# A post-norm attention and expert block on eight cores: a third PSUM buffer for gate and up, and the first expert set between V's last products

## The chip, the cores and the metric

The kernel runs on the eight cores of one Trainium2 chip. The cores share nothing but the inputs: each takes 512 tokens (half of one of four sequences of 1024) through the whole block. The metric is device time in microseconds of the slowest core. A core has TensorE (PE, with its weight loads PEld), VectorE (DVE), ScalarE (ACT), GpSimd (POOL), and SyncE (SP), which here only issues DMAs. Each engine works through its own queue of instructions in order; semaphores tie the queues together.

## What is computed

Cut to what matters (x is 4 x 1024 x 128, 16 heads of 8, 8 experts of 256, two of them taken per token):

```python
qkv = x @ w_qkv;  q, k, v = heads(qkv)
out = softmax(q @ k.T / sqrt(8)) @ v @ w_out
x1 = layernorm(x + out)
weights, indices = top_k(softmax(x1 @ router_w.T), 2)
weights = weights / (weights.sum(-1) + 1e-6)
gate, up = split(x1 @ w13)                 # for every expert
y = (silu(gate) * up) @ w2                 # for every expert
result = layernorm(x1 + sum over the taken experts of weights * y)
```

The experts are computed densely: every token goes through all eight, and a share (the weight, or zero) is multiplied in between gate times up and the down product.

## The kernel before

**Tiling.** A core's 512 tokens are two groups of 256. Attention goes pair of heads by pair of heads (8 pairs in each group, 16 in all), and a pair in four entries of two key tiles, so there are 64 entries. The loop over n stands in each engine's program and sets the order there: PE writes the scores of entry n (`score`, L485, a block of four matmuls), ACT takes their exponential (`exponentiate`, L753), and two entries later PE multiplies by V (`times_v`, L504, tiles of 128x32 of the array). Eight entries ahead, PE also makes whole score rows for DVE's running maximum (`score_max`, L464; the last ones fall in entry 55). Scores and maxima rotate through three PSUM buffers `wide` of two banks each. `psO` is one bank for V's products, `psM` one for all small things (turns, projections, logits), which takes one at a time: each use waits for the reader of the use before (`take_misc`, L528).

**Around the end of attention.** After four entries of a pair, ACT copies its output (`copy_out`, L765); V's first product of the pair after waits for it. After two pairs (a quad), PE turns the output (`turn_out`, L557) and DVE normalises it. The first group's attention is complete half-way, and its later steps are strewn over the second group's entries at fixed n (L1074 to L1078): projection, residual and norm on DVE, then `turn_x1(0)` at n = 58, a copy to `x1T_sb` and a rounding to `x1T_hi` on ACT (L775), the remainder `x1T_lo` on POOL (L425), the router's `route(0)` at 59, ranking and shares on DVE (L945 to L982), `turn_shares(0)` at 62, a copy on ACT (L788). SP then stores the shares to memory and loads them back to all partitions in two DMAs of experts 0 to 1 and 2 to 7 (`spread_shares`, L348), both on one semaphore.

**Idle products.** `idle_products` (L453) multiplies zeros and adds them to `psO`, which changes nothing. In `times_v` two of them stand before V's products of entries from 54 on, except a pair's first.

**Experts.** After the loop, 16 steps f (8 experts for each of two groups): `gate(f)` and `up(f)` (L663, L670), six matmuls each (two blocks of three products of high and low parts), into `psB[f % 2]`; ACT takes the silu of gate (L824), DVE multiplies up in (L1011) and the share two steps later (L1017); four steps later PE adds the down product to y (`down`, L675). The first group's y and the second's lie in the two banks of `wide[2]`. Between the steps stands the second group's chain: turn of the last quad, turn of the attention (`turn_att(1)`, L564), projection, residual and norm, `turn_x1(1)` in step 5, `route(1)` in step 6, `turn_shares(1)` in step 7. At the end, y is copied (`copy_y`, L830), turned, normalised and stored. PE enters the steps with four waits:

```python
            pe.wait_ge(exp_done, ENTRIES)
            pe.wait_ge(w_split, NX)
            pe.wait_ge(max_done, ENTRIES)
            pe.wait_ge(ident_rounded, 1)
```

Of the kernel before, what the change touches and what calls it, by code (L numbers as in the profile page):

```python
# [22 lines left out]
ALU = mybir.AluOpType  # L23
# [4 lines left out]
P = 128  # L28
# [42 lines left out]
PBUF = 4  # L71
IDLE_AGAIN, IDLE_LAST = ENTRIES - AHEAD - LAG, 2
VCOLS = 32

NX, NI = 8, 256
TAKEN = 2
BLOCKS = NI // P
# [84 lines left out]
def post_ln_block(nc, head_rows, xT, xres, w_qkv, w_out, router_t, w13, w2, out):  # L162
    share_scratch = nc.dram_tensor("share_scratch", (GROUPS, NX * GT, P), F32).ap()

    with ExitStack() as ctx:
# [77 lines left out]
        psM = bank("psM")  # L243
        psB = wide[0:2]
        psY = [wide[2][:, g * BANK:g * BANK + G] for g in range(GROUPS)]
        y_turned_in = [[psM[:, t * P:(t + 1) * P] for t in range(GT)], [psO[:, 0:P], wide[0][:, 0:P]]]

# [26 lines left out]
        shares_copied, shares_stored = sem("shares_copied"), sem("shares_stored")  # L274
        shares_in = [sem(f"shares_in{g}") for g in range(GROUPS)]
        dve_step = sem("dve_step")
# [47 lines left out]
        def _(sp):  # L324
# [23 lines left out]
            def spread_shares(g):  # L348

                sp.wait_ge(shares_copied, g + 1)  # L350
                sp.dma_start(share_scratch[g], shares_sb[:, :]).then_inc(shares_stored, 16)
                sp.wait_ge(shares_stored, (g + 1) * 16)
                for first, last in ((0, 2), (2, NX)):
                    row = share_scratch[g:g + 1, first * GT:last * GT, :].rearrange("o r p -> o (r p)")
                    sp.dma_start(share_in[:, g, first:last, :].rearrange("p e t -> p (e t)"),
                                 row.to_broadcast([P, (last - first) * G])).then_inc(shares_in[g], 16)

# [83 lines left out]
        def _(pe):  # L441
# [62 lines left out]
            def times_v(n):  # L504

                pg, j = divmod(n, PER_PAIR)
                pair = pg % PAIRS
                pe.wait_ge(exp_done, n + 1)
                if j == 0:

                    need(pe, out_copied, pg)
                elif n < IDLE_UNTIL:
                    idle_products(IDLE_MORE, psO[:, pg % 2 * P:(pg % 2 + 1) * P], adds=True)
                elif n >= IDLE_AGAIN:
                    idle_products(IDLE_LAST, psO[:, pg % 2 * P:(pg % 2 + 1) * P], adds=True)
# [100 lines left out]


            for n in range(-AHEAD, ENTRIES + LAG):
                if 0 <= n < ENTRIES:
# [12 lines left out]
                for pg in pair_turned_at(n):  # L632
                    if pg == 0:
                        pe.wait_ge(ident_ready, 1)
                    turn_max(pg)
                if n > PER_QUAD and n % PER_QUAD == TURN_OUT and n < ENTRIES:
                    turn_out(n // PER_QUAD - 1)
# [8 lines left out]
                if n == AT_SHARES:  # L646
                    turn_shares(0)

            def three_passes(target, high, low, high_t, low_t):
                nc.tensor.matmul(target, high, high_t, start=True, stop=False)  # L650
                nc.tensor.matmul(target, high, low_t, start=False, stop=False)  # L651
                return nc.tensor.matmul(target, low, high_t, start=False, stop=True)  # L652

            def gate_or_up(f, which):
                g, e = divmod(f, NX)
                tokens = x1T_hi[:, g, :], x1T_lo[:, g, :]
                for blk in range(BLOCKS):
                    cols = slice(which * NI + blk * P, which * NI + (blk + 1) * P)
                    at = which * BANK + blk * G
                    last = three_passes(psB[f % 2][:, at:at + G], w13_hi[:, e, cols], w13_lo[:, e, cols], *tokens)  # L660
                return last

            def gate(f):  # L663
                if f % NX == 0:
                    pe.wait_ge(x1T_split, f // NX + 1)

                need(pe, silu_done, f - 1)
                gate_or_up(f, 0).then_inc(gate_ready, 1)

            def up(f):  # L670

                need(pe, up_used, f - 1)
                gate_or_up(f, 1).then_inc(up_ready, 1)

            def down(f):  # L675

                g, e = divmod(f, NX)
                y_bank = psY[g]
                if e == 0:
                    nc.tensor.matmul(y_bank, ident_r[:, :], x1T_hi[:, g, :], start=True, stop=False)  # L680
                    nc.tensor.matmul(y_bank, ident_r[:, :], x1T_lo[:, g, :], start=False, stop=False)
                pe.wait_ge(h_done, f + 1)
                for blk in range(BLOCKS):
                    last = nc.tensor.matmul(y_bank, w2_sb[:, e, blk, :], hT[:, f % HBUF, blk, :], start=False,  # L684
                                            stop=(f in (NX - 1, STEPS - 2) and blk == BLOCKS - 1))
                last.then_inc(y_ready, 1)

            pe.wait_ge(exp_done, ENTRIES)
            pe.wait_ge(w_split, NX)
            pe.wait_ge(max_done, ENTRIES)  # L690
            pe.wait_ge(ident_rounded, 1)
            for f in range(STEPS + DLAG - 1):
                if f < STEPS:
                    gate(f)
                if f == 0:
                    turn_out(QUADS - 1)
                if f == 1:
                    turn_att(1)
                if f == 5:
                    turn_x1(1)  # L700
                if f == 6:
                    route(1)
                if f < STEPS:
                    up(f)
                if f == 1:
                    project_out(1)
                if f >= DLAG:
                    down(f - DLAG)
                if f == NX - 1:
                    turn_shares(1)  # L710
                if f == NX + 5:
                    turn_y()
# [3 lines left out]
        def _(act):  # L716
# [78 lines left out]
            for n in range(-AHEAD, ENTRIES):  # L795
# [18 lines left out]
                if n == AT_TURN:  # L814
                    copy_attT(0)
                if n == AT_X1:
                    copy_x1T(0)
                if n == AT_ROUTE:
                    router_exps(0)
                if n == AT_SHARES:  # L820
                    copy_shares(0)
            copy_out(PGS - 1)

            def silu(f):  # L824
                act.wait_ge(gate_ready, f + 1)

                need(act, h_done, f - SILUS + 1)
                nc.scalar.activation(silu_sb[:, f % SILUS].rearrange("p b t -> p (b t)"), psB[f % 2][:, 0:BANK], ACT.Silu).then_inc(silu_done, 1)  # L828

# [5 lines left out]
            for f in range(STEPS):  # L835
                silu(f)
                if f == 0:
# [12 lines left out]
        def _(dve):  # L850
# [94 lines left out]
            def rank_logits(g):  # L945
# [9 lines left out]
                last.then_inc(ranked_ready, 1)  # L955

            def mark_taken(g):

# [25 lines left out]
            for n in range(-AHEAD, ENTRIES):  # L984
                m = n + AHEAD
                if m < ENTRIES:
# [3 lines left out]
                    if m % UNITS == UNITS - 1:  # L990
                        join_max(m // UNITS)
                if n > PER_QUAD and n % PER_QUAD == TURN_OUT:
                    normalize(n // PER_QUAD - 1)
# [7 lines left out]
                if n == AT_PROJECT + 2 + GT:  # L1001
                    add_eps(0)
                if n == AT_X1 - 2:
                    inverse_root(0)
                    norm1(0)
                if n == AT_ROUTE:
                    rank_logits(0)
                    mark_taken(0)
                    share(0)

            def up_times(f):  # L1011
# [3 lines left out]
                nc.vector.tensor_tensor(silu, psB[f % 2][:, BANK:2 * BANK].rearrange("p (b t) -> p b t", b=BLOCKS), silu, ALU.mult).then_inc(up_used, 1)  # L1015

            def share_times(f):  # L1017
                g, e = divmod(f, NX)
                if e == 0:
                    dve.wait_ge(shares_in[g], 2 * 16)  # L1020
                dve.wait_ge(up_used, f + 1)
# [53 lines left out]
AT_PROJECT = AT_TURN + 1  # L1075
AT_X1 = ENTRIES - AHEAD + 2
AT_ROUTE = AT_X1 + 1
AT_SHARES = AT_X1 + 4  # L1078

# [36 lines left out]
```

## Time and profile before

| | |
|---|---|
| three runs, us | 158.73, 158.79, 161.12 (median 158.79) |
| profiled execution, us | 158.76 |
| its span on the slowest core, us | 156.9 (the cores: 155.9 to 156.9) |
| mean granted PE clock | 0.993 to 0.996 of 2.4 GHz |
| PE busy | 143.9 us, 92% |
| DVE busy | 119.2 us, 76% |
| ACT busy | 100.5 us, 64% |
| POOL busy | 25.7 us, 16% |

The span runs from the first to the last instruction of the slowest core; the execution's time has 1.9 us more around it. Busy shares are means over stages: until about 98 us DVE's maxima, ACT's exponentials and PE go side by side, from 112 us on PE does the experts. Matmuls on PE overlap, so a row's own duration is longer than its distance to the next row, and distances between starts are what PE's work costs. Times of a row are from the span's start.

### The profile page before, as it was taken

Reading aid. Unit: us, or ns where it says so; the run is one execution under the profiler, and the core shown is the slowest. Engines: PE = TensorE matmul, PEld = TensorE weight load, DVE = VectorE, ACT = ScalarE, POOL = GpSimd, SP = SyncE. Lnnn points to the kernel's source line nnn. Section 1 sums busy time; section 2 is a strip of 40 time slices with the busy share of each in tenths; the row PEclk is TensorE's granted clock in tenths of the full one; section 3 lists DMA queues with packets and bytes.
Section 4 is the critical chain, followed back from the end, with each engine's and each line's share of the span. In section 5 each row is a group of like instructions: output and inputs, shape, how many; then the busy total and the mean of one; then the engine's idle time right before and its main releaser. Section 6 shows DMA issues by size and latency. Waiting matters only on the chain.

```text
span 156.9 us, 4343 instructions; the slowest of 8 cores (155.9 to 156.9 us)
## 1 busy us (share of the span) xinstructions
PE 143.9 (92%) x1810; PEld 99.9 (64%) x1810; DVE 119.2 (76%) x212; ACT 100.5 (64%) x151; POOL 25.7 (16%) x36
## 2 busy tenths in 40 slices
PE   0888979999999999999999999999999999999960
PEld 0322646666565556665656665666799999999950
DVE  4069989898989989989999999624179895386763
ACT  3335467888988889888888888888643673323100
POOL 8914500320331233030000001010001100001010
PEclk9999999999999999999999999999999999999998
DMA  3551448443163300000000000000170001700000
GB/s 101 153 131 39 95 118 175 97 138 103 38 156 100 105 3 4 1 1 5 4 1 5 0 7 1 5 0 4 26 242 6 2 0 32 242 0 0 0 33 33
DMA packets 6290, 8.64 MB, mean 55 GB/s; under 512 B 992, under 2 KB 3776, under 8 KB 6272
## 3 DMA queue, kind: packets, MB, share of 16 engines
q1 hardware_dynamic: 5888, 7.99, 18.8%
q10 hardware_dynamic: 384, 0.40, 1.0%
q8 instruction: 14, 0.23, 0.6%
q14 instruction: 4, 0.03, 0.1%
HBM read 6.30 MB, written 0.28 MB: 42 GB/s over the span
## 4 chain that ended last, share of the span: by engine, by line
PE 74%; issue 9%; ACT 6%; DMA 4%; DVE 3%; POOL 1%; POOLq 0%; DVEq 0%; ACTq 0%
PE psO L520 21%; PE wide L500 13%; PE wide L481 9%; PE wide L684 5%; PE wide L650 4%; PE wide L652 4%; PE wide L651 4%; ACT probs L757 4%; PE psO L456 3%; DMA w_qk_sb<-w_qkv 2%; PE psM L561 2%; DMA KX<-k_parts 2%; PE psM L555 1%; PE psO L446 1%; PE psM L446 1%
## 5 line engine op out<-in xcount | busy, mean ns | idle before, releaser
L868 DVE TENSOR_REDUCE maxima<-wide 128x2 f32<-128x1024 f32 x64 | 77.6, 1222 | 6.1 <-PE wide L481 5.0
L757 ACT ACTIVATE probs<-wide 128x1024 f32<-128x1024 f32 x64 | 65.4, 1021 | 11.5 <-PE wide L500 9.6
L520 PE MATMUL psO<-probs,VX 128*32 128x128 f32 x1024 | 41.2, 279 | 0.2
L481 PE MATMUL wide<-KX,QX 32*128 32x512 f32 x128 | 31.7, 493 | 2.5 <-DVE KX L858 1.2
L520 PEld LDWEIGHTS psO<-probs,VX 128*32 128x32 f32 x1024 | 24.1, 109 | 13.0 <-issue 10.5
L500 PE MATMUL wide<-QX,KX 32*128 32x256 f32 x256 | 32.1, 328 | 0.0
L500 PEld LDWEIGHTS wide<-QX,KX 32*128 32x128 f32 x256 | 18.9, 183 | 10.8 <-issue 8.6
L828 ACT ACTIVATE silu_sb<-wide 128x512 f32<-128x512 f32 x16 | 9.6, 598 | 18.4 <-PE wide L652 18.4
L650 PE MATMUL wide<-x1T_hi,w_hi 128*128 128x256 f32 x64 | 20.4, 319 | 0.0
L652 PE MATMUL wide<-x1T_hi,w_lo 128*128 128x256 f32 x64 | 18.1, 283 | 0.0
L651 PE MATMUL wide<-x1T_lo,w_hi 128*128 128x256 f32 x64 | 18.1, 283 | 0.0
L481 PEld LDWEIGHTS wide<-KX,QX 32*128 32x128 f32 x128 | 11.8, 181 | 8.9 <-DVE KX L858 2.9
L417 POOL TENSOR_TENSOR w_lo<-w_in,w_hi 128x512 fp32r<-128x512 f32 x8 | 10.2, 1273 | 40.4 <-ACT w_hi L751 40.4
L1015 DVE TENSOR_TENSOR silu_sb<-wide,silu_sb 128x512 f32<-128x512 f32 x16 | 11.0, 689 | 7.2 <-PE wide L652 5.8
L684 PE MATMUL wide<-hT,w_sb 128*128 128x256 f32 x60 | 14.9, 379 | 0.0
L423 POOL TENSOR_TENSOR var<-moment,minus_half 128x2 f32<-128x2 f32 x4 | 2.8, 696 | 66.3 <-DVE moment L916 66.3
L1024 DVE TENSOR_TENSOR hT<-silu_sb,share_in 128x512 f32<-128x512 f32 x16 | 11.1, 706 | 2.0 <-DMA share_in<-share_scratch 2.0
L650 PEld LDWEIGHTS wide<-x1T_hi,w_hi 128*128 128x128 f32 x64 | 12.2, 191 | 0.5 <-issue 0.2
L651 PEld LDWEIGHTS wide<-x1T_lo,w_hi 128*128 128x128 f32 x64 | 12.2, 191 | 0.2
L652 PEld LDWEIGHTS wide<-x1T_hi,w_lo 128*128 128x128 f32 x64 | 12.2, 190 | 0.0
L684 PEld LDWEIGHTS wide<-hT,w_sb 128*128 128x128 f32 x60 | 10.5, 190 | 1.0
L446 PE MATMUL psO<-xT_sb,w_rows_sb 128*128 128x512 f32 x2 | 2.1, 1140 | 4.7 <-ACT w_rows_sb L725 4.7
(119 smaller groups left out, 115.0 us busy)
## 6 DMA issues: line engine op xcount, KB each, us to landing
w_in<-w SPq DMA_DIRECT2D x8, 256.0 KB, 3.1
share_in<-share_scratch SPq DMA_DIRECT2D x2, 768.0 KB, 6.6
w_sb<-w SPq DMA_DIRECT2D x8, 128.0 KB, 3.9
KX<-k_parts SPq DMA_DIRECT2D x3, 256.0 KB, 4.4
xT_sb<-xT SPq DMA_DIRECT2D x2, 256.0 KB, 3.4
share_in<-share_scratch SPq DMA_DIRECT2D x2, 256.0 KB, 4.9
QX<-q_parts SPq DMA_DIRECT2D x3, 128.0 KB, 2.4
KX<-k_parts ACTq DMA_DIRECT2D x2, 128.0 KB, 2.6
```

The costliest lines, as they stand in the source:

```text
L417: nc.gpsimd.tensor_tensor(w13_lo[:, e, :], w13_in[:, e % WBUF, :], w13_hi[:, e, :].bitcast(F32), ALU.subtract).then_inc(w_split, 1)
L481: last = nc.tensor.matmul(target[:, head * BANK:(head + 1) * BANK], QX[rows, at, token:token + P], KX[rows, at, half * BANK:(half + 1) * B ...
L500: last = nc.tensor.matmul(target[:, head * BANK + k * G:head * BANK + (k + 1) * G], KX[rows, at, keys], QX[rows, at, g * G:(g + 1) * G], s ...
L520: last = nc.tensor.matmul(psO[at:at + VCOLS, pg % 2 * P:(pg % 2 + 1) * P], VX[:, j * KT + k, 2 * pair + head, :], probs[:, n % PBUF, head ...
L650: nc.tensor.matmul(target, high, high_t, start=True, stop=False)
L651: nc.tensor.matmul(target, high, low_t, start=False, stop=False)
L652: return nc.tensor.matmul(target, low, high_t, start=False, stop=True)
L684: last = nc.tensor.matmul(y_bank, w2_sb[:, e, blk, :], hT[:, f % HBUF, blk, :], start=False, stop=(f in (NX - 1, STEPS - 2) and blk == BLO ...
L757: nc.scalar.activation(probs[:, n % PBUF].rearrange("p h t -> p (h t)"), wide[buffer_of("scores", n)][:, :], ACT.Exp, scale=SCALE).then_in ...
L868: nc.vector.tensor_reduce(maxima[:, pg % 2, half, :, tile], wide[buffer_of("maxima", m)][:, :].rearrange("p (h k) -> p h k", h=2), AX_X, A ...
L1015: nc.vector.tensor_tensor(silu, psB[f % 2][:, BANK:2 * BANK].rearrange("p (b t) -> p b t", b=BLOCKS), silu, ALU.mult).then_inc(up_used, 1)
L1024: nc.vector.tensor_tensor(hT[:, f % HBUF], silu_sb[:, f % SILUS], share_in[:, g, e, :].unsqueeze(1).to_broadcast([P, BLOCKS, G]), ALU.mult ...
```

## The change

- **Buffers.** `psB` is now all three `wide` buffers (in the order in which the last three entries leave them), gate and up of step f use `psB[f % 3]`; both groups' y lie in the two halves of `psO`. The second group's first down product waits for the copy of the first group's y, and that copy stands one silu earlier on ACT.
- **First expert.** `gate(0)` moves into the attention loop, behind V's products of entry 61, and `up(0)` behind those of entry 62. Their waits move with them. The turn of the last quad, of the attention and the projection keep an order between the steps that begins behind `gate(1)`.
- **Idle products** end before entry 60.
- **Silu table.** An activation of one column directly after the last exponential makes ACT load the table there.
- **First router chain.** `turn_x1(0)`, `route(0)` and `turn_shares(0)` move one n earlier (57, 58, 61); the turn of the seventh quad moves from n = 61 to 60. The copies of the turned tokens (two) and shares (one) of the first group go from ACT to DVE.
- **Shares' semaphores.** Each of the two loads has its own.

The diff, cut to its core (`three_passes`, `gate_or_up`, `gate`, `up` and `down` also stand ahead of the loop now, where they were behind it):

```diff
-IDLE_AGAIN, IDLE_LAST = ENTRIES - AHEAD - LAG, 2
+IDLE_AGAIN, IDLE_END, IDLE_LAST = ENTRIES - AHEAD - LAG, ENTRIES - 4, 2
+FIRST_SHARES = 2
...
-        psB = wide[0:2]
-        psY = [wide[2][:, g * BANK:g * BANK + G] for g in range(GROUPS)]
-        y_turned_in = [[psM[:, t * P:(t + 1) * P] for t in range(GT)], [psO[:, 0:P], wide[0][:, 0:P]]]
+        psB = [wide[buffer_of("scores", ENTRIES - BUFFERS + i)] for i in range(BUFFERS)]
+        psY = [psO[:, g * G:(g + 1) * G] for g in range(GROUPS)]
+        y_turned_in = [[psM[:, t * P:(t + 1) * P] for t in range(GT)], [psB[(STEPS - 3 + t) % BUFFERS][:, 0:P] for t in range(GT)]]
...
-        shares_in = [sem(f"shares_in{g}") for g in range(GROUPS)]
+        shares_in = [[sem(f"shares_in{g}_{piece}") for piece in range(2)] for g in range(GROUPS)]
...
-                elif n >= IDLE_AGAIN:
+                elif IDLE_AGAIN <= n < IDLE_END:
...
             def gate(f):
                 if f % NX == 0:
                     pe.wait_ge(x1T_split, f // NX + 1)
+                if f == 0:
+                    pe.wait_ge(w_split, NX)
+                    pe.wait_ge(max_done, ENTRIES)
+                    pe.wait_ge(ident_rounded, 1)
+                if f < BUFFERS:
+                    pe.wait_ge(exp_done, ENTRIES - BUFFERS + 1 + f)
...
-                need(pe, silu_done, f - 1)
+                need(pe, silu_done, f - BUFFERS + 1)
...
             def down(f):
...
                 if e == 0:
+                    need(pe, y_copied, g)
...
-                if n > PER_QUAD and n % PER_QUAD == TURN_OUT and n < ENTRIES:
+                if PER_QUAD < n < ENTRIES - PER_QUAD and n % PER_QUAD == TURN_OUT or n == LAST_TURN:
                     turn_out(n // PER_QUAD - 1)
...
+                if n == ENTRIES - 1:
+                    gate(0)
+                if n == ENTRIES:
+                    up(0)
+
+            for f in range(1, STEPS + DLAG - 1):
                 if f < STEPS:
                     gate(f)
-                if f == 0:
+                if f == 1:
                     turn_out(QUADS - 1)
-                if f == 1:
-                    turn_att(1)
+                if f == 2:
+                    project_out(1)
...
                 if f == 1:
-                    project_out(1)
+                    turn_att(1)
...
-                if n == AT_X1:
-                    copy_x1T(0)
                 if n == AT_ROUTE:
                     router_exps(0)
-                if n == AT_SHARES:
-                    copy_shares(0)
+            nc.scalar.activation(unread[:, :], zero_sb[:, 0:1], ACT.Silu)
             copy_out(PGS - 1)
...
-                if f == NX + 4:
+                if f == NX + 3:
                     copy_y(0)
...
+            def keep_x1T():
+                dve.wait_ge(x1_turned, 1)
+                nc.vector.tensor_copy(x1T_sb[:, :], psM[:, 0:G]).then_inc(x1T_ready, 1)
+                dve.wait_ge(x1T_ready, 1)
+                nc.vector.tensor_copy(x1T_hi[:, 0, :], x1T_sb[:, :]).then_inc(x1T_high, 1)
+
+            def keep_shares():
+                dve.wait_ge(shares_turned, 1)
+                nc.vector.tensor_copy(shares_sb[:, :], psM[0:NX * GT, 0:P]).then_inc(shares_copied, 1)
...
-                if e == 0:
-                    dve.wait_ge(shares_in[g], 2 * 16)
+                if e in (0, FIRST_SHARES):
+                    dve.wait_ge(shares_in[g][0 if e == 0 else 1], 16)
...
-AT_X1 = ENTRIES - AHEAD + 2
+AT_X1 = ENTRIES - AHEAD + 1
 AT_ROUTE = AT_X1 + 1
+LAST_TURN = AT_X1 + 3
```

What this makes of the order on PE, from the turn of the first group's tokens (`x_sb`) on. Scores write `wide` from `QX,KX`, V's products write `psO` from `probs,VX`, the idle products read `zero_sb`, and the last two turns are those of the seventh quad (`oT_sb`) and the shares. Before:

```order
L584 MATMUL psM<-ident,x_sb 128x128 x2
L500 MATMUL wide<-QX,KX 128x256 x4
L456 MATMUL psO<-zero_sb 128x128 x2
L520 MATMUL psO<-probs,VX 32x128 x8
L590 MATMUL psM<-router_sb,x1T_sb 128x8 x2
...
L561 MATMUL psM<-ident,oT_sb 128x128 x2
L500 MATMUL wide<-QX,KX 128x256 x4
L520 MATMUL psO<-probs,VX 32x128 x8
L596 MATMUL psM<-ident,shares 128x128
```

After:

```order
L585 MATMUL psM<-ident,x_sb 128x128 x2
L501 MATMUL wide<-QX,KX 128x256 x4
L521 MATMUL psO<-probs,VX 32x128 x8
L591 MATMUL psM<-router_sb,x1T_sb 128x8 x2
...
L562 MATMUL psM<-ident,oT_sb 128x128 x2
L501 MATMUL wide<-QX,KX 128x256 x4
L457 MATMUL psO<-zero_sb 128x128 x2
L521 MATMUL psO<-probs,VX 32x128 x8
L597 MATMUL psM<-ident,shares 128x128
```

The turn of the tokens now stands ahead of the scores of entry 58 (no idle products follow: entry 56 is a pair's first); the turn of the quad stands ahead of the scores of entry 61, no longer of 62.

The end of V's products on PE. `L650` to `L652` before, `L620` to `L622` after, are the three products of a block of gate or up. Before:

```order
L500 MATMUL wide<-QX,KX 128x256 x4
L456 MATMUL psO<-zero_sb 128x128 x2
L520 MATMUL psO<-probs,VX 32x128 x8
L456 MATMUL psO<-zero_sb 128x128 x2
L520 MATMUL psO<-probs,VX 32x128 x8
L456 MATMUL psO<-zero_sb 128x128 x2
L520 MATMUL psO<-probs,VX 32x128 x8
L650 MATMUL wide<-x1T_hi,w_hi 128x256
```

After (gate and up of expert 0 each have their second block of three left out):

```order
L501 MATMUL wide<-QX,KX 128x256 x4
L521 MATMUL psO<-probs,VX 32x128 x8
L620 MATMUL wide<-x1T_hi,w_hi 128x256
L621 MATMUL wide<-x1T_lo,w_hi 128x256
L622 MATMUL wide<-x1T_hi,w_lo 128x256
...
L521 MATMUL psO<-probs,VX 32x128 x8
L620 MATMUL wide<-x1T_hi,w_hi 128x256
...
L521 MATMUL psO<-probs,VX 32x128 x8
L620 MATMUL wide<-x1T_hi,w_hi 128x256
```

Three idle visits are gone; six matmuls of gate stand between the products of entries 61 and 62, six of up between those of 62 and 63.

ACT from the last exponentials on (`oT_sb` is a pair's output copy). Before:

```order
L757 ACTIVATE probs<-wide 128x1024
L791 COPY shares_sb<-psM 16x128
L757 ACTIVATE probs<-wide 128x1024
L768 COPY oT_sb<-psO 128x128
L828 ACT_TABLE_LOAD
L828 ACTIVATE silu_sb<-wide 128x512
```

After:

```order
L765 ACTIVATE probs<-wide 128x1024 x2
L826 ACT_TABLE_LOAD
L826 ACTIVATE unread<-zero_sb 128x1
L776 COPY oT_sb<-psO 128x128
L833 ACTIVATE silu_sb<-wide 128x512 x2
```

The table load moved from behind the last pair's output copy to ahead of it, and the shares' copy left the queue.

## Rows read from the trace of the kernel before

**Rows 1.** Busy time in two stretches; the columns stand in the first row.

```profile
core 2: us, PE busy (x) PEld busy (x) DVE busy (x) ACT busy (x) POOL busy (x), PEclk, DMA share, GB/s
56.00:98.00 42.00, 41.71 (x685) 25.40 (x681) 39.49 (x52) 35.41 (x51) 4.52 (x4) 1.00 0.01 3
112.00:146.00 34.00, 34.00 (x252) 32.72 (x251) 23.96 (x64) 14.58 (x25) 2.12 (x3) 1.00 0.21 63
```

**Rows 2.** Order of time on PE, end of attention: start us, us, instructions merged.

```profile
101.30 0.50 PE L500 MATMUL wide<-QX,KX 32*128 32x256 f32 x4
101.95 0.64 PE L520 MATMUL psO<-probs,VX 128*32 128x128 f32 x16
...
107.11 0.44 PE L561 MATMUL psM<-ident,oT_sb 128*128 128x128 f32 x2
107.48 0.50 PE L500 MATMUL wide<-QX,KX 32*128 32x256 f32 x4
108.05 0.64 PE L520 MATMUL psO<-probs,VX 128*32 128x128 f32 x16
...
108.88 0.50 PE L500 MATMUL wide<-QX,KX 32*128 32x256 f32 x4
109.31 0.29 PE L456 MATMUL psO<-zero_sb 128*128 128x128 bf16 x2
109.53 0.65 PE L520 MATMUL psO<-probs,VX 128*32 128x128 f32 x16
110.10 0.29 PE L456 MATMUL psO<-zero_sb 128*128 128x128 bf16 x2
...
111.11 0.64 PE L520 MATMUL psO<-probs,VX 128*32 128x128 f32 x16
111.69 0.39 PE L650 MATMUL wide<-x1T_hi,w_hi 128*128 128x256 f32 x1
111.91 0.28 PE L651 MATMUL wide<-x1T_lo,w_hi 128*128 128x256 f32 x1
112.03 0.28 PE L652 MATMUL wide<-x1T_hi,w_lo 128*128 128x256 f32 x1
...
112.50 0.38 PE L561 MATMUL psM<-ident,oT_sb 128*128 128x128 f32 x2
112.64 0.36 PE L650 MATMUL wide<-x1T_hi,w_hi 128*128 128x256 f32 x1
```

**Rows 3.** Order of time on ACT, end of attention and the first y copy.

```profile
101.54 0.26 ACT L768 COPY oT_sb<-psO 128x128 f32<-128x128 f32 x1
...
107.64 0.27 ACT L768 COPY oT_sb<-psO 128x128 f32<-128x128 f32 x1 [0.19 <-PE psM L561]
...
109.42 1.02 ACT L757 ACTIVATE probs<-wide 128x1024 f32<-128x1024 f32 x1 [0.18 <-PE wide L500]
...
112.11 1.28 ACT L828 ACT_TABLE_LOAD   x1
...
139.24 0.37 ACT L833 COPY yT_sb<-wide 128x256 f32<-128x256 f32 x1
```

**Rows 4.** Order of time on PE, expert stage.

```profile
120.10 1.02 PE L684 MATMUL wide<-hT,w_sb 128*128 128x256 f32 x4
...
121.68 0.38 PE L584 MATMUL psM<-ident,x_sb 128*128 128x128 f32 x2
...
136.96 1.03 PE L684 MATMUL wide<-hT,w_sb 128*128 128x256 f32 x4
...
139.26 0.28 PE L680 MATMUL wide<-x1T_hi,ident_r 128*128 128x256 f32 x1
```

**Rows 5.** Order of time on DVE, from the first router's ranking on.

```profile
104.77 0.25 DVE L949 MAX8 ranked<-psM 128x8 f32<-128x8 f32 x2 [4.05 <-PE psM L590]
...
116.09 0.41 DVE L931 TENSOR_TENSOR res_sb<-psM,xres_sb 128x256 f32<-128x256 f32 x1
...
118.36 0.69 DVE L1024 TENSOR_TENSOR hT<-silu_sb,share_in 128x512 f32<-128x512 f32 x1 [0.24 <-DMA share_in<-share_scratch]
...
120.14 0.60 DVE L941 TENSOR_SCALAR x_sb<-res_sb,moment,var 128x128 f32<-128x128 f32 x2
```

More of the change, by code:

```diff
@@ L352, in spread_shares @@
                 sp.wait_ge(shares_stored, (g + 1) * 16)
-                for first, last in ((0, 2), (2, NX)):
+                for piece, (first, last) in enumerate(((0, FIRST_SHARES), (FIRST_SHARES, NX))):
                     row = share_scratch[g:g + 1, first * GT:last * GT, :].rearrange("o r p -> o (r p)")
                     sp.dma_start(share_in[:, g, first:last, :].rearrange("p e t -> p (e t)"),
-                                 row.to_broadcast([P, (last - first) * G])).then_inc(shares_in[g], 16)
+                                 row.to_broadcast([P, (last - first) * G])).then_inc(shares_in[g][piece], 16)
             sp.wait_ge(kx_cleared, 1)
@@ L615, in last_down, with three_passes, gate_or_up, gate @@
                     nc.tensor.matmul(y_turned_in[1][t], yT_sb[:, t * P:(t + 1) * P], ident[:, :], start=False, stop=True).then_inc(y_turned, 1)
+            def three_passes(target, high, low, high_t, low_t):
+                nc.tensor.matmul(target, high, high_t, start=True, stop=False)
+                nc.tensor.matmul(target, high, low_t, start=False, stop=False)
+                return nc.tensor.matmul(target, low, high_t, start=False, stop=True)
+            def gate_or_up(f, which):
+                g, e = divmod(f, NX)
+                tokens = x1T_hi[:, g, :], x1T_lo[:, g, :]
+                for blk in range(BLOCKS):
+                    cols = slice(which * NI + blk * P, which * NI + (blk + 1) * P)
+                    at = which * BANK + blk * G
+                    last = three_passes(psB[f % BUFFERS][:, at:at + G], w13_hi[:, e, cols], w13_lo[:, e, cols], *tokens)
+                return last
+            def gate(f):
+                if f % NX == 0:
+                    pe.wait_ge(x1T_split, f // NX + 1)
+                if f == 0:
[5 more added lines that the diff above has]
+                need(pe, silu_done, f - BUFFERS + 1)
+                gate_or_up(f, 0).then_inc(gate_ready, 1)
+            def up(f):
+                need(pe, up_used, f - BUFFERS + 1)
+                gate_or_up(f, 1).then_inc(up_ready, 1)
+            def down(f):
+                g, e = divmod(f, NX)
+                y_bank = psY[g]
+                if e == 0:
+                    need(pe, y_copied, g)
+                    nc.tensor.matmul(y_bank, ident_r[:, :], x1T_hi[:, g, :], start=True, stop=False)
+                    nc.tensor.matmul(y_bank, ident_r[:, :], x1T_lo[:, g, :], start=False, stop=False)
+                pe.wait_ge(h_done, f + 1)
+                for blk in range(BLOCKS):
+                    last = nc.tensor.matmul(y_bank, w2_sb[:, e, blk, :], hT[:, f % HBUF, blk, :], start=False,
+                                            stop=(f in (NX - 1, STEPS - 2) and blk == BLOCKS - 1))
+                last.then_inc(y_ready, 1)
             for n in range(-AHEAD, ENTRIES + LAG):
@@ L647, in _ @@
                     turn_shares(0)
[L649 to L661, printed above, removed]
@@ L663, in gate @@
-            def gate(f):
-                if f % NX == 0:
-                    pe.wait_ge(x1T_split, f // NX + 1)
-                need(pe, silu_done, f - 1)
[L668 to L678, printed above, removed]
-                if e == 0:
[L680 to L686, printed above, removed]
@@ L827, in silu @@
                 need(act, h_done, f - SILUS + 1)
-                nc.scalar.activation(silu_sb[:, f % SILUS].rearrange("p b t -> p (b t)"), psB[f % 2][:, 0:BANK], ACT.Silu).then_inc(silu_done, 1)
+                nc.scalar.activation(silu_sb[:, f % SILUS].rearrange("p b t -> p (b t)"), psB[f % BUFFERS][:, 0:BANK], ACT.Silu).then_inc(silu_done, 1)
             def copy_y(g):
@@ L836, in _ @@
                 silu(f)
-                if f == 0:
+                if f == 1:
                     copy_attT(1)
@@ L991, in _ @@
                         join_max(m // UNITS)
-                if n > PER_QUAD and n % PER_QUAD == TURN_OUT:
+                if PER_QUAD < n < ENTRIES - PER_QUAD and n % PER_QUAD == TURN_OUT:
                     normalize(n // PER_QUAD - 1)
@@ L1002, in _ @@
                     add_eps(0)
-                if n == AT_X1 - 2:
+                if n == AT_X1 - 1:
                     inverse_root(0)
                     norm1(0)
+                if n == AT_X1:
+                    keep_x1T()
                 if n == AT_ROUTE:
@@ L1009, in _ @@
                     share(0)
+                if n == LAST_TURN:
+                    normalize(n // PER_QUAD - 1)
+                if n == AT_SHARES:
+                    keep_shares()
             def up_times(f):
@@ L1014, in up_times @@
                 silu = silu_sb[:, f % SILUS]
-                nc.vector.tensor_tensor(silu, psB[f % 2][:, BANK:2 * BANK].rearrange("p (b t) -> p b t", b=BLOCKS), silu, ALU.mult).then_inc(up_used, 1)
+                nc.vector.tensor_tensor(silu, psB[f % BUFFERS][:, BANK:2 * BANK].rearrange("p (b t) -> p b t", b=BLOCKS), silu, ALU.mult).then_inc(up_used, 1)
             def share_times(f):
                 g, e = divmod(f, NX)
-                if e == 0:
-                    dve.wait_ge(shares_in[g], 2 * 16)
+                if e in (0, FIRST_SHARES):
+                    dve.wait_ge(shares_in[g][0 if e == 0 else 1], 16)
                 dve.wait_ge(up_used, f + 1)
```

5 lines of the change are left out of this document (removed).

## The prediction

> **What bounds the kernel now.** I read the stretches table first, because the change touches only the end of attention and what follows it. In the 34 us from 112 to 146, TensorE (PE) is busy for 34.00 us at a granted clock of 1.00, which is its 2.4 GHz level, while ACT works 14.58 and DVE 23.96 [rows 1]. So the expert stage is a queue of PE work: a result that another engine has ready earlier there is worth nothing unless PE had been waiting for it, and it never was.
>
> The end of attention comes next, in the order of time on PE [rows 2]. A score block lasts 0.43 us (108.88 to 109.31) and V's products of one entry 0.57 (109.53 to 110.10). Between these, PE stands still in two places. Score 58 starts at 101.30 and so ends at 101.73, but the following products start at 101.95: 0.22 us, until ACT's copy of the former pair's output (101.54 + 0.26) is seen [rows 3]. Score 62 ends at 107.48 + 0.43 = 107.91 and the products start at 108.05: 0.14 us, again for such a copy (107.64 + 0.27), which itself sat 0.19 behind the turn of the quad before it, issued on PE at 107.11. Everything else there is PE work, part of it the idle products on zeros (109.31, 110.10 and one between 110.10 and 111.11).
>
> **What the change removes.** *Idle products.* The new upper bound (entry 60) drops the visits in entries 61, 62 and 63. One costs 109.53 - 109.31 = 0.22 us [rows 2], and PE has real work queued behind each, so all of it comes back: 3 x 0.22 = **-0.66**. They were there for PE's clock; from 56 to 98 us the kernel runs without any, and the granted clock is 1.00 [rows 1]. With gate and up in their place PE is never emptier than there. I price the clock at nothing and keep it as a rival.
>
> *The two waits.* With the first turn of tokens one entry earlier, its 0.37 us (a visit like 107.11 to 107.48 [rows 2]) now lie ahead of score 58, which then ends near 102.10, after the copy (101.80): the 0.22 goes. The turn of the seventh quad (the wait's cause at 107.91) moves an entry ahead, so that the copy of pair 14 waits for its own products and exponential alone. Counting on from 101.30 with the durations above, PE is ready for the products of entry 60 at 107.93 and the copy ends about 107.82; with some 0.14 from its end to PE's start (107.91 to 108.05 before) 0.03 remains. Both together: **-0.33**, with 0 for the second wait at the worst and -0.36 at the best.
>
> **What it adds.** *Two visits.* Gate and up of expert 0 cost PE the same 6 x 0.12 us (111.91 to 112.03 [rows 2]) wherever they stand. New is that PE leaves the 128x32 tiles of V's products and comes back, twice more. Going in shows in a row: the first gate matmul takes 111.69 to 111.91, 0.10 over the 0.12. Coming back from such a product shows nowhere; lower bound 0, so 0.10 a visit. Upper bound: two transposes take 0.37 between products and scores (107.11 to 107.48) but 0.14 among the experts' matmuls (112.50 to 112.64): 0.23 a visit. I take 0.17, between them, since the entry is like one and the exit unknown: **+0.34**, ends 0.20 and 0.46. The Trainium skill's page "TensorEngine Tiling (Array Packing)" (Tiling Modes, Key Properties) speaks against this part: a change of tiling mode, not of the tile alone, drains the engine. The trace agrees for the entry (0.10); charging the exit the same makes 0.40 for both visits and the sum -0.59.
>
> *A wait on y.* Both groups' y now lie in one bank, so the second group's first product waits until ACT has copied the first group's. Before, that copy ran at 139.24 to 139.61, and the product at 139.26 [rows 3, 4]: left where it was, it would cost 0.35. It is moved ahead of one silu and then needs only the last down product of the group (136.96 + 1.03 = 137.99), so it ends near 138.4, 0.8 us in time. I count 0, at worst 0.35. The Trainium skill's "PSUM — Partial Sum Buffer" (Terms) gives the reason for the wait: a matmul that starts an accumulation clears the written marks of its whole bank. No run here shows that.
>
> **What it moves at no price.** The silu table (1.28 us at 112.11 [rows 3]) now loads after the last exponential, which ended at 109.42 + 1.02 = 110.44 and comes no later now; so it is in by 111.8, while PE does gate, products and up. Before, it delayed only silu 0, which PE's gate 2 needed later still; with three buffers PE asks for it one expert later again. Two-buffer waits cost nothing in a stretch where PE is busy 34.00 of 34, so a third gains nothing. Token and share copies on DVE: nearest row 0.41 for 128x256 from PSUM [rows 5], so the first is ready about 102.2, and the router's products come at 102.67; DVE idled 4.05 us there. Were that cover gone, up to 0.4 would show. Splitting the shares' semaphore frees the 0.24 us DVE waited before the first share product at 118.36; but this ended at 119.05 and PE's down came at 120.10 [rows 4], so nothing on PE.
>
> **Sum.** -0.66 - 0.33 + 0.34 = -0.65. The profiled execution took 158.76 us, its span and what lies around it, against a median of 158.79: **158.1 us**. With the best ends -0.66 - 0.36 + 0.20 = -0.82, with the worst of waits and visits -0.66 - 0.22 + 0.46 = -0.42: 157.9 to 158.3 for this case.
>
> **Rivals.** *Nothing gained.* If leaving and re-entering V's tiles costs 0.50 a visit, (0.66 + 0.33) / 2, the gain is gone: 158.8. For it: no row has the exit, and y's wait could add up to 0.35. Against it: the dearest visit seen has 0.23.
>
> *Slower: the second group's chain.* V's last products end before at 111.69 [rows 2]; now two visits of 0.72 + 0.17 stand ahead of them, so they end at 111.69 - 0.99 + 1.78 = 112.48, 0.8 later, while PE comes to the turn of the second group's tokens 0.65 earlier, at 121.03 instead of 121.68 [rows 4]. Before, the tokens were normalised at 120.14 + 0.60 = 120.74 [rows 5], 9.05 us after V's last products. At 9.05 again they come at 121.53: PE waits 0.50 and the gain shrinks to 0.15 (158.6); beyond 9.20 us the kernel is slower, one for one. If the pair's last copy finds itself behind the table load in full, 1.28 more, the stall is 1.78 and the time 158.76 - 0.65 + 1.78 = 159.9. Against it: the projection now stands one half expert (0.72) nearer to V's products; DVE loses its 0.24 wait; the load is in by 111.8, ahead of those products. I reckon the tokens at 120.1 to 120.8, in time.
>
> *The clock.* If PE's clock fell to 1.2 GHz when the zeros are gone, each matmul of the stretch would take twice its time: 5 us of work would add 5 (163). Against it stand the 42 us without idle products at 1.00 [rows 1].
>
> *More gain.* Three copies leave ACT's queue among the last exponentials. If PE's blocks there hide as much waiting again as the 0.33 that the rows show, it is 157.8. Against it: PE's rows add up without a gap but the two above.
>
> **How the numbers follow.** Forecast 0.62, nothing gained 0.18, the slower chain 0.12 (nearly all under 160), the clock 0.03, more gain 0.05. The time is the forecast's. The range, 157.5 to 159.0, takes in the forecast, no gain, more gain and the mild end of the chain; it leaves out its worse part and the clock, with some share for terms mis-sized in either direction. Two per cent, 3.2 us, is about what a measurement of this kernel tells from no change: faster by more would need five times the sum (0.02); slower by more is the clock and the far end of the chain (0.04); within it 0.94.
>
> **What would show it.** Idle products gone after entry 60, and PE without a gap from score 58 to the last down. Between the last products of V, gate and up at about 0.89 a visit; 1.2 or more is the first rival. The turn of the second group's tokens on PE with nothing idle before it: right; an idle there after DVE's normalisation: the second rival. The granted clock at 1.00 from 100 to 146. Wrong altogether would be a time that moves by over a microsecond with these rows unchanged.

## The result, and the profile after

The changed kernel takes **158.40 us** (median of 7 runs, 158.05 to 158.46) against 158.79 before; the ratio is 0.9969, with a 95% interval of 0.9960 to 0.9978. Run again beside the experiments it had 0.9967 (0.9955 to 0.9978). The kernel is about 0.5 us faster; 0.65 was forecast. A few executions take over 1.5% longer than the others of their kernel (the 161.12 before is one), and all ratios here leave these out.

The slowest core differs between executions (core 2 before, core 6 after), and its first 100 us vary by some tenths, so the change is best read in one stretch that lies in every execution: on PE, from the turn of the last pair's maxima to the turn of the second group's tokens. The row that opens it before, on PE in order of time:

```profile
99.88 0.27 PE L555 MATMUL psM<-ident,row_max 128*4 128x128 f32 x1
```

It ends at 121.68 [rows 4]: 121.68 - 99.88 = 21.80 us, on each of the eight cores to 0.01. After, the same view (score blocks are L501 now, V's products L521, gate and up L620 to L622, turns L556, L562, L570, L585, the projection L578, the first product of a group's y L657):

```profile
100.24 0.27 PE L556 MATMUL psM<-ident,row_max 128*4 128x128 f32 x1
...
102.04 0.50 PE L501 MATMUL wide<-QX,KX 32*128 32x256 f32 x4
102.47 0.64 PE L521 MATMUL psO<-probs,VX 128*32 128x128 f32 x16
...
107.88 0.50 PE L501 MATMUL wide<-QX,KX 32*128 32x256 f32 x4
108.31 0.65 PE L521 MATMUL psO<-probs,VX 128*32 128x128 f32 x16
...
109.89 0.38 PE L620 MATMUL wide<-x1T_hi,w_hi 128*128 128x256 f32 x1
110.11 0.28 PE L621 MATMUL wide<-x1T_lo,w_hi 128*128 128x256 f32 x1
...
110.58 0.28 PE L622 MATMUL wide<-x1T_hi,w_lo 128*128 128x256 f32 x1
110.79 0.65 PE L521 MATMUL psO<-probs,VX 128*32 128x128 f32 x16
111.36 0.39 PE L620 MATMUL wide<-x1T_hi,w_hi 128*128 128x256 f32 x1
...
112.27 0.64 PE L521 MATMUL psO<-probs,VX 128*32 128x128 f32 x16
...
113.66 0.38 PE L562 MATMUL psM<-ident,oT_sb 128*128 128x128 f32 x2
113.80 0.36 PE L620 MATMUL wide<-x1T_hi,w_hi 128*128 128x256 f32 x1
114.00 0.28 PE L621 MATMUL wide<-x1T_lo,w_hi 128*128 128x256 f32 x1
...
114.48 0.28 PE L622 MATMUL wide<-x1T_hi,w_lo 128*128 128x256 f32 x1
114.70 0.41 PE L570 MATMUL psM<-ident,att_sb 128*128 128x128 f32 x2
...
115.55 0.28 PE L622 MATMUL wide<-x1T_hi,w_lo 128*128 128x256 f32 x1
115.67 0.62 PE L578 MATMUL psM<-wout_sb,attT_sb 128*128 128x128 f32 x4
116.04 0.36 PE L620 MATMUL wide<-x1T_hi,w_hi 128*128 128x256 f32 x1
...
121.53 0.38 PE L585 MATMUL psM<-ident,x_sb 128*128 128x128 f32 x2
...
139.12 0.28 PE L657 MATMUL psO<-x1T_hi,ident_r 128*128 128x256 f32 x1
```

From 100.24 to 121.53 it is 21.29, and 21.28 or 21.29 on every core: **0.52 us less**. What answers to [rows 2]: score 58 starts at 102.04 and its products 0.43 later, score 62 at 107.88 and its products 0.43 later; both waits are gone to the last hundredth. Gate 0 takes from 109.89 to 110.79, up 0 from 111.36 to 112.27: 0.90 and 0.91 a visit, 0.18 and 0.19 over six times 0.12. The way in costs 0.22 for the first matmul where 0.12 is usual, the way out 0.21 after the last one (110.58 to 110.79).

The stretch that answers to the second of [rows 1] shows the same clock and the same full PE:

```profile
core 6: us, PE busy (x) PEld busy (x) DVE busy (x) ACT busy (x) POOL busy (x), PEclk, DMA share, GB/s
112.00:146.00 34.00, 34.00 (x261) 32.28 (x261) 23.78 (x64) 13.64 (x25) 2.13 (x3) 1.00 0.22 63
```

ACT after [rows 3]: the table load, the last output copy, silus 0 and 1, the copy of the turned attention and that of the first group's y:

```profile
110.47 1.28 ACT L826 ACT_TABLE_LOAD   x1
...
112.98 0.27 ACT L776 COPY oT_sb<-psO 128x128 f32<-128x128 f32 x1 [1.01 <-PE psO L521]
113.15 1.31 ACT L833 ACTIVATE silu_sb<-wide 128x512 f32<-128x512 f32 x2
115.15 0.38 ACT L781 COPY attT_sb<-psM 128x256 f32<-128x256 f32 x1 [0.68 <-PE psM L570]
...
137.88 0.37 ACT L838 COPY yT_sb<-psO 128x256 f32<-128x256 f32 x1 [0.99 <-PE psO L661]
```

DVE after [rows 5]: the last normalisation of the attention and the tokens of the second group.

```profile
114.33 0.23 DVE L904 TENSOR_TENSOR att_sb<-psM,inv_sum 128x64 f32<-128x64 f32 x1
...
120.05 0.60 DVE L946 TENSOR_SCALAR x_sb<-res_sb,moment,var 128x128 f32<-128x128 f32 x2
```

### The profile page after: what moved, and what is told of

The parts are those of the page before. It is cut to its first block, busy times and chain, and to the rows that moved or that the text cites. A ratio compares the mean times of both kernels' runs of the same rounds, so it can differ in the third digit from the quotient of the medians.

```text
span 156.7 us, 4333 instructions; the slowest of 8 cores (155.6 to 156.7 us)
## 1 busy us (share of the span) xinstructions
PE 144.6 (92%) x1804; PEld 99.9 (64%) x1804; DVE 120.1 (77%) x215; ACT 99.9 (64%) x149; POOL 25.7 (16%) x36
## 4 chain that ended last, share of the span: by engine, by line
PE 75%; issue 9%; ACT 5%; DMA 4%; DVE 3%; POOL 1%; POOLq 0%; DVEq 0%; ACTq 0%
PE psO L521 21%; PE wide L501 13%; PE wide L482 9%; PE psO L661 5%; PE wide L620 5%; PE wide L622 4%; PE wide L621 4%; ACT probs L765 4%; PE psO L457 3%; DMA w_qk_sb<-w_qkv 2%; PE psM L562 2%; DMA KX<-k_parts 2%; PE psM L556 1%; PE psO L447 1%; PE wide L447 1%
## 5 line engine op out<-in xcount | busy, mean ns | idle before, releaser
L521 PE MATMUL psO<-probs,VX 128*32 128x128 f32 x1024 | 41.2, 279 | 0.0
L521 PEld LDWEIGHTS psO<-probs,VX 128*32 128x32 f32 x1024 | 24.1, 109 | 12.8 <-issue 10.6
L501 PE MATMUL wide<-QX,KX 32*128 32x256 f32 x256 | 32.0, 328 | 0.0
L501 PEld LDWEIGHTS wide<-QX,KX 32*128 32x128 f32 x256 | 18.9, 183 | 10.8 <-issue 8.7
L620 PE MATMUL wide<-x1T_hi,w_hi 128*128 128x256 f32 x64 | 20.6, 322 | 0.0
L622 PE MATMUL wide<-x1T_hi,w_lo 128*128 128x256 f32 x64 | 18.1, 283 | 0.0
L661 PE MATMUL psO<-hT,w_sb 128*128 128x256 f32 x60 | 14.9, 378 | 0.0
L620 PEld LDWEIGHTS wide<-x1T_hi,w_hi 128*128 128x128 f32 x64 | 12.2, 190 | 0.9 <-issue 0.6
L622 PEld LDWEIGHTS wide<-x1T_hi,w_lo 128*128 128x128 f32 x64 | 12.2, 190 | 0.0
L661 PEld LDWEIGHTS psO<-hT,w_sb 128*128 128x128 f32 x60 | 10.5, 190 | 1.0
```

The lines of the kernel that those rows point to most:

```text
L501: last = nc.tensor.matmul(target[:, head * BANK + k * G:head * BANK + (k + 1) * G], KX[rows, at, keys], QX[rows, at, g * G:(g + 1) * G], s ...
```

## The experiments

None of these kernels leaves out any of the computation. "The stretch" is the one above: 21.80 before, 21.28 with the change. Ratios are to the kernel before, on the same chip.

**Idle products alone.** The kernel before, with one line changed:

```diff
-                elif n >= IDLE_AGAIN:
+                elif IDLE_AGAIN <= n < ENTRIES - 4:
```

> The kernel before, with only the idle products of entries 61 to 63 taken out. Theory (PE's queue is the sum of its pieces): three visits of 0.22 us go, -0.66; but nothing stands between V's last products now, so those of entry 63 meet the last exponential (109.42 + 1.02 = 110.44 us in the trace before, seen some 0.15 later) and wait about 0.15: -0.5, so about 158.3. Rival (the zeros only filled time in which PE would have waited): 158.8, no change. Rival clock: granted clock under 1.00 between 109 and 125 us and a time over 159.

Measured: 158.16 us, ratio 0.9961 (0.9947 to 0.9976); the stretch is 21.17, that is -0.63. On PE the last three entries' products now stand in one row:

```profile
109.25 1.83 PE L520 MATMUL psO<-probs,VX 128*32 128x128 f32 x48
111.02 0.39 PE L650 MATMUL wide<-x1T_hi,w_hi 128*128 128x256 f32 x1
```

From 109.25 to 111.02 it is 1.77 us for three times 0.57, which leaves 0.06 for the wait for the last exponential, not 0.15. The zeros cost PE their 0.22 a visit; the rival that they filled waiting time is out. The granted clock is 1.00 in every 4 or 5 us from 96 to 125, so the clock rival is out too.

**The router's step alone.** The kernel before with the new `AT_X1` and `LAST_TURN`, and with the calls that follow from them; copies on ACT, idle products and experts as before.

```diff
-AT_X1 = ENTRIES - AHEAD + 2
+AT_X1 = ENTRIES - AHEAD + 1
 AT_ROUTE = AT_X1 + 1
+LAST_TURN = AT_X1 + 3
```

> The kernel before, with only the first router chain and the seventh quad's turn a step earlier (the copies stay on ACT, the idle products and the experts as before). Theory: the two waits of PE for ACT's output copies (0.22 and 0.14 us) go, -0.33 to -0.36, about 158.45; the products of entries 56 and 60 start 0.43 us after their scores' start. Rival (the waits only move, since with its copies ACT is the slower one there): 158.8.

Measured: 158.45 us, ratio 0.9979 (0.9970 to 0.9988); the stretch is 21.45, -0.36. Scores 58 and 62 and the products behind them:

```profile
101.68 0.50 PE L500 MATMUL wide<-QX,KX 32*128 32x256 f32 x4
102.11 0.64 PE L520 MATMUL psO<-probs,VX 128*32 128x128 f32 x16
...
107.52 0.50 PE L500 MATMUL wide<-QX,KX 32*128 32x256 f32 x4
107.96 0.65 PE L520 MATMUL psO<-probs,VX 128*32 128x128 f32 x16
```

0.43 and 0.44 us: both waits of PE for ACT are gone, with the copies still on ACT. The rival that they would only move is out.

**The first expert behind the loop again, without the early table load.**

```diff
-                if n == ENTRIES - 1:
-                    gate(0)
-                if n == ENTRIES:
-                    up(0)
-            for f in range(1, STEPS + DLAG - 1):
+            for f in range(STEPS + DLAG - 1):
...
-            nc.scalar.activation(unread[:, :], zero_sb[:, 0:1], ACT.Silu)
```

with the turns, the projection and the copy of the turned attention at the steps of the kernel before.

> The changed kernel with the first expert's gate and up behind the loop again, the second group's chain in the order of the kernel before, and no early load of the silu table. Theory (the insertion only adds two visits to the array's other tiling, 0.18 us each, and 0.10 to 0.14 of waiting behind a later normalisation): these 0.5 go, a wait of about 0.15 for the last exponential comes: 158.40 - 0.35 = about 158.05, faster than the change. Rival (the insertion is what gains, since gate and up cover the wait for the last exponentials): 158.8 or more, slower than the change.

Measured: 157.74 us, ratio 0.9937 (0.9924 to 0.9949), clear of the change's interval; the stretch is 20.84, 0.44 less than with the change.

```profile
108.93 1.83 PE L521 MATMUL psO<-probs,VX 128*32 128x128 f32 x48
110.70 0.39 PE L620 MATMUL wide<-x1T_hi,w_hi 128*128 128x256 f32 x1
```

V's products take 108.93 to 110.70, again 1.77: the wait for the last exponential that the inserted expert could cover is 0.06. So the insertion, with the early load and the order of the chain that go with it, costs PE 0.44 net, that is about 0.50 less the 0.06 that it covers.

**The table load alone taken out of the change.**

```diff
-            nc.scalar.activation(unread[:, :], zero_sb[:, 0:1], ACT.Silu)
```

> The changed kernel without the activation that loads the silu table early. The prediction priced the early load at nothing: by it 158.4. Rival (the copy of the second group's turned attention stands behind two silus now, and these behind a load of 1.28 us that starts only after the last output copy): the copy ends near 116.25 in place of 115.53 us, PE waits some 0.7 us ahead of the projection, and the time is about 159.1.

Measured: 158.74 us, ratio 0.9994 (0.9984 to 1.0003); the stretch is 21.68, 0.40 more than with the change. On ACT and, below it, on PE (the last matmul of gate 2, the projection, the first of up 2):

```profile
113.07 1.28 ACT L832 ACT_TABLE_LOAD   x1
...
115.34 0.38 ACT L781 COPY attT_sb<-psM 128x256 f32<-128x256 f32 x1
```

```profile
115.34 0.28 PE L622 MATMUL wide<-x1T_hi,w_lo 128*128 128x256 f32 x1
115.77 0.71 PE L578 MATMUL psM<-wout_sb,attT_sb 128*128 128x128 f32 x4
116.24 0.36 PE L620 MATMUL wide<-x1T_hi,w_hi 128*128 128x256 f32 x1
```

The copy of the turned attention ends at 115.72, and the projection starts 0.43 after the last matmul of gate 2 instead of 0.12 (115.55 to 115.67 with the change): 0.31 of waiting. The projection itself then takes 0.47 instead of 0.37, which makes up the 0.40. Without the early load the new order is dearer, as the rival says, but its 0.7 was too much: counted from the start of the stretch (100.05 here, 100.24 with the change), the copy ends 0.38 later than with the change and not 0.72.

**The first expert behind the loop, the table load kept.**

> The changed kernel with the first expert behind the loop again, but the early load of the silu table kept. Theory (the load is only free behind the inserted products): V's last products end before the load does, the last pair's output copy waits behind it, and the turn of the last quad comes some 0.45 us later than without the load: 157.74 + 0.45 = about 158.2. Rival (the load is free wherever ACT has nothing else): 157.74.

Measured: 158.11 us, ratio 0.9966 (0.9952 to 0.9980); the stretch is 21.23, 0.39 more than without the load. ACT, then PE:

```profile
110.14 1.28 ACT L822 ACT_TABLE_LOAD   x1
...
111.54 0.25 ACT L772 COPY oT_sb<-psO 128x128 f32<-128x128 f32 x1
```

```profile
110.75 0.39 PE L620 MATMUL wide<-x1T_hi,w_hi 128*128 128x256 f32 x1
...
111.94 0.41 PE L562 MATMUL psM<-ident,oT_sb 128*128 128x128 f32 x2 [0.21 <-ACT oT_sb L772]
```

The load runs to 111.42, while V's last products ended at 110.75; the output copy starts at 111.54 and PE waits for it ahead of the turn. The same load is worth 0.40 with the insertion and costs 0.39 without it.

**Two buffers instead of three.** `psB` cut to the first two buffers, `f % 2` and waits one step nearer.

> The changed kernel with gate and up in two PSUM buffers instead of three, all else as in the change. The prediction priced the third buffer at nothing, since PE never waited for a buffer in the experts: by it 158.40, and 21.28 us on PE from the turn of the last pair's maxima to the turn of the second group's tokens, as with the change. Rival (the first expert between V's last products needs the third buffer, since gate 2 would wait for silu 0): 0.2 us or more longer in that stretch, 158.6 or more.

Measured: 158.27 us, ratio 0.9970 (0.9959 to 0.9981), the stretch 21.28. The third buffer is worth nothing here.

**Copies back on ACT.** `copy_x1T(0)` and `copy_shares(0)` in ACT's loop, `keep_x1T` and `keep_shares` out of DVE's.

> The changed kernel with the first group's token and share copies on ACT, as before the change. Theory (PE is what counts there and ACT had 2 us to spare among the last exponentials): 158.40, the stretch stays 21.28. Rival (the copies delay exponentials on which PE's products then wait): 0.2 to 0.5 us longer, 158.6 to 158.9.

Measured: 158.34 us, ratio 0.9973 (0.9963 to 0.9983), the stretch 21.28. The move to DVE is worth nothing, and with it falls the rival "more gain", which counted on these copies.

**The copy of y where it was.**

```diff
-                if f == NX + 3:
+                if f == NX + 4:
                     copy_y(0)
```

> The changed kernel with the copy of the first group's y behind silu 12 again, where it stood before. The prediction gives 0.35 us for this; counted on in the changed kernel's trace the copy would end near 139.47 us and the second group's first product start near 139.6 in place of 139.12: 0.35 to 0.5 us more, 158.75 to 158.9. Rival (one later product of 0.1 us is caught up by PE behind it): 158.40.

Measured: 158.68 us, ratio 0.9998 (0.9986 to 1.0009), 0.003 above the change's, or some 0.5 us. The stretch, which lies before, is unchanged at 21.28. ACT, then PE:

```profile
138.37 0.60 ACT L833 ACTIVATE silu_sb<-wide 128x512 f32<-128x512 f32 x1 [1.70 <-PE wide L622]
138.87 0.37 ACT L838 COPY yT_sb<-psO 128x256 f32<-128x256 f32 x1
```

```profile
138.77 0.28 PE L622 MATMUL wide<-x1T_hi,w_lo 128*128 128x256 f32 x1
139.29 0.39 PE L657 MATMUL psO<-x1T_hi,ident_r 128*128 128x256 f32 x1 [0.23 <-ACT yT_sb L838]
139.51 0.28 PE L658 MATMUL psO<-x1T_lo,ident_r 128*128 128x256 f32 x1
```

The second group's first product starts 0.52 after the matmul ahead of it instead of 0.12: 0.40 of waiting for the copy. It then takes 0.22 to the next one instead of 0.12, so the whole is 0.50, as in the time: nothing behind it catches up. From 112 to 146 us PE counts as busy for 33.77 us in this run.

**No idle products at all in the last entries.**

```diff
-                elif IDLE_AGAIN <= n < IDLE_END:
+                elif n < 0:
```

> The changed kernel with the other five visits of idle products (entries 54, 55, 57, 58, 59) taken out as well. Theory (each is 0.22 us of PE's queue): up to -1.1 us while ACT keeps up; ACT needs 1.04 us an exponential against 1.00 of PE's score and products, with some 2 us of ACT idle in the stretch, so between -0.5 and -1.1: 157.3 to 157.9. Rival (ACT or the router's chain on DVE is next, and PE waits where the zeros stood): 158.3. Rival clock: a granted clock under 1.00 between 100 and 125 us and a time over 158.4.

Measured: 157.54 us, ratio 0.9923 (0.9910 to 0.9936). The stretch, in which four of the five visits lay, is 20.65: of 4 x 0.22 = 0.88 PE kept 0.63. The granted clock stays 1.00 in every 4 us from 96 to 120. What came back is seen at two places, 0.07 at score 58 (0.50 to its products) and the rest at score 62:

```profile
106.58 0.50 PE L501 MATMUL wide<-QX,KX 32*128 32x256 f32 x4
107.19 0.64 PE L521 MATMUL psO<-probs,VX 128*32 128x128 f32 x16
```

0.61 to the products, 0.18 over the block's 0.43: PE meets ACT's output copy again.

**The two together**: no insertion, no early load, no late idle products.

> The changed kernel with the first expert behind the loop again, no early table load, and none of the late idle products: the two best readings so far together. Theory (pieces of PE's queue add up): against the changed kernel 0.44 us go with the insertion and 0.85 with the five visits, but PE, further ahead, meets the last exponential and gives back 0.1 to 0.15: about 157.1 to 157.2. Rival (both gains are the same waiting, taken twice): 157.5 to 157.7, no better than either alone.

Measured: **157.06 us**, ratio 0.9899 (0.9884 to 0.9915), faster than the change, run beside it (0.9967), and than the kernel without the insertion. From the kernel without late idle products the ratios alone hardly part it (0.9910 to 0.9936), but the stretch does: 20.17 is 0.48 below that kernel and 0.67 below the one without insertion.

Score 62's wait is still there: 0.60 to its products (106.98 to 107.58), 0.17 over the block.

**The changed kernel again**, on the same chip as these two.

> The changed kernel as it is, beside the other two on one chip: 158.3 to 158.4, and 21.28 us in the stretch on PE. It is here so that the versions without the insertion are compared with it and not only with the kernel before.

Measured: 158.14 us, ratio 0.9967 (0.9955 to 0.9978), the stretch 21.28.

## Why the prediction was right, and where it was off

The sum was -0.65, the stretch shows -0.52, the ratio -0.5 us. That is inside the -0.42 to -0.82 of the prediction's own ends, though 158.40 lies a little above the 158.3 that it made of them. The stated range says less, since it also holds a kernel that gains nothing; what speaks for the prediction are its terms. It took 2% for what a measurement tells from no change, but the ratio's interval, 0.9960 to 0.9978, tells 0.3%. Step by step:

- **PE is the bound.** Right: each experiment's time moves as its stretch does (the late copy of y costs behind the stretch), and what changed only buffers or other engines' queues (two buffers, copies on ACT) moved nothing. But "34.00 of 34" does not show that PE never waited. A matmul's row lasts 0.28 where the next one starts 0.12 later, so a wait of up to 0.16 leaves no trace in the busy time. With the change the same 34.00 holds a wait of 0.10 (below), and with the late copy of y 33.77 stands for a wait of 0.40.
- **Idle products, -0.66.** Right: -0.63 alone, with 0.06 of waiting in their place. The clock held without them, and without the other five as well; that rival is out.
- **The two waits, -0.33.** Right: -0.36, the best end.
- **Two visits, +0.34.** Right: 0.18 + 0.19 = 0.37. The part that no row had shown, the way out, is 0.09, close to the 0.10 of the way in. The rival "nothing gained" needed 0.50 a visit and falls. That these costs come from a change of tiling is not shown for the way in: the first gate matmul behind the turns of the last quad takes 0.20 too (113.80 to 114.00), on the same 128x128 tile. The way out speaks for it more, 0.21 into V's products against 0.12 into the projection, which stays on 128x128. The Trainium skill's "TensorEngine Tiling (Array Packing)" (Tiling Modes, Key Properties) says that a change of tiling mode drains the engine. The rows agree so far: the first gate matmul behind V's products takes 0.22, as does the first product behind a full stop of PE (139.29 to 139.51 with the late copy of y). No run here sets the tiling alone apart.
- **The wait on y, 0 and 0.35 if the copy stayed.** Right: the copy ends at 138.25, the product comes at 139.12. Left behind silu 12 the wait is 0.40, and 0.10 more goes into the product behind it. That cleared marks are the reason for the wait is not shown and hardly fits: the first group's sums are complete before the second group's first product, so only the copy that reads them is at stake. No run here has this order without the wait.
- **The slower chain.** The tokens of the second group were normalised at 120.65 and PE came for them at 121.53, 0.88 in hand: the rival didn't come true where it was looked for. But this is **the step that was off**. The prediction counted it in favour of the change that the projection stands a half expert nearer to V's products, and looked for lateness only at the turn of the tokens. The chain's first link was closer: between the turn of the last quad and that of the attention PE had two half experts of work before, and now has one, up 1. The quad's turn starts at 113.66, DVE's normalisation ends at 114.33 + 0.23 = 114.56, and the turn of the attention starts at 114.70, 0.14 later (as PE's start behind a copy of ACT in the prediction) and 0.22 after the last matmul of up 1 (114.48), not 0.12. Without the insertion and the early load, where the two half experts are back, it starts 0.11 after the matmul ahead. These 0.10, and 0.03 in the turn and the matmul behind it, are the 0.13 between -0.65 (-0.66 - 0.36 + 0.37, by the measured terms) and -0.52.
- **The table load at no price.** The sum was not touched, but the reason was wrong, so this term came out by luck. The prediction looked at the old order, where the load delays only silu 0. In the new order the copy of the turned attention stands behind silus 0 and 1, so a late load would hold up the projection: the early load is worth 0.40 there, and without the insertion it costs 0.39. The cost that it takes away is one that the same change brings in.
- **Third buffer, DVE copies, at nothing.** Right, both measured. The two semaphores for the shares were not tried alone; PE did not wait for shares, before or after.

So the change is two gains of 1.02 us and an insertion that gives half of it back: 1.02 - 0.37 - 0.13 = 0.52. Without the insertion and its early load the kernel takes 157.74, faster than with them.

## What to carry to other kernels

Where one engine's queue is full, price every edit by what it puts into that queue, visits between products of another tiling among them, and look at whoever hands it work at each place, the nearest hand-over first and not only the last. Work moved forward to cover a wait must be weighed against the wait that is really there: here 0.06 us was covered at a price of 0.50. An early table load can be right beside one edit and wrong without it, so try parts of a change apart before keeping the whole. Read short waits from the distances between starts, since overlapping rows hide them in the busy time.

## What the runs showed of the hardware

The shares' store took longer when it was issued earlier. SP before, then after (the store, then the two loads, which wait for it):

```profile
109.27 0.35 SPq L351 DMA_DIRECT2D share_scratch<-shares_sb  x1
111.32 0.82 SPq L355 DMA_DIRECT2D share_in<-share_scratch  x2
```

```profile
108.29 0.35 SPq L352 DMA_DIRECT2D share_scratch<-shares_sb  x1
111.31 0.82 SPq L356 DMA_DIRECT2D share_in<-share_scratch  x2
```

Before, it is 2.05 us from the store's issue to the loads'; after, 3.02. Counted from the start of the stretch, the store is issued 1.34 us earlier but the loads only 0.37. On the eight cores it is 1.91 to 2.18 before and 2.94 to 3.47 after. With the router's step alone, where ACT still copies the shares, it is 3.01 to 3.45, so the longer time goes with the earlier step and not with the engine that copies. PE waited for none of it, and why the store took longer stays open.
